# Input kept by key thirds in a space shared with the attention, with the attention's first loads issued during the value products

## The diff under test

The normalised input, high and low part, now lies in one space ordered by thirds of the positions, and the attention's keys, queries and values are laid over it: keys in the first third, queries and values behind. The value products run by thirds, both channel halves of a third after each other, and so do the units of the maxima, whose results are stored in three parts. As soon as a third has been used, SyncE issues loads into its space, while the value products go on: all keys after the first third; the first query block after the second; two of three groups of values after their stores. The units begin at slot 5 instead of 3. The two constant blocks that the attention kept or copied by VectorE are now set in the first stage (`k1`) or loaded by GpSimd's queue (`ka`) from a scratch copy. The stage no longer waits for its last stores; those who read them wait. The maxima are loaded for each of the five query blocks, instead of in two parts.

```diff
-FIRST_SLOT = 3
+FIRST_SLOT = 5
+def v_slot(m):
+    third, vh, i = m // VSLOTS3, m % VSLOTS3 // KT3, m % KT3
+    return vh, third * KT3 + i
...
+class Operands:
...
+        self.space = sb("space", [P, 2 * CT * S], F32R)
+        self.x = self.space.rearrange("p (j a c k) -> p j a c k", j=KG, a=2, c=CT)
...
+        self.k0 = part(0, 2 * S).rearrange("p (s k) -> p s k", s=2)
+        self.k1 = part(2 * S, 2 * S)[0:QROWS].rearrange("p (s k) -> p s k", s=2)
+        self.q0 = part(4 * S, 2 * S).rearrange("p (s k) -> p s k", s=2)
+        size, at = 2 * KG * QMAX, 6 * S
+        self.q1 = [part(at, size)[0:QROWS].rearrange("p (s j q) -> p s j q", s=2, j=KG)]
+        self.v = part(at + size, S).rearrange("p (t d) -> p t d", d=P)
...
 # prepare, SyncE
-                for p in range(2, PIECES0):
+                sp.wait_ge(hot_set, 2)
+                sp.dma_start(hotD, ka.bitcast(F32)[D:P, 0]).then_inc(shared.hot_stored, 16)
+                sp.dma_start(wvraw[D:QROWS].rearrange("p t n -> p (t n)"), hot_d).then_inc(hot_loaded, 16)
...
+                load_qa_when_free(2)
+                load_qa_when_free(3)
+                sp.wait_ge(v_product, VSLOTS3)
+                for g in range(3):
+                    for step in range(KL - 1):
+                        shared.load_kv(sp, 0, g, step)
+                store_max(0)
+                load_qa_when_free(4)
+                load_qa_when_free(5)
+                sp.wait_ge(v_product, 2 * VSLOTS3)
+                for step in range(QL):
+                    shared.load_q(sp, 0, 0, step)
+                sp.wait_ge(max_stored[0], 32)
+                shared.load_max(sp, 0, 0)
+                store_max(1)
+                for i in range(2):
+                    sp.wait_ge(v_stored[i], (2 * VSLOTS3 + KT3) // 2 * 16)
+                for g in range(2):
+                    shared.load_kv(sp, 0, g, KL - 1)
+                store_max(2)
...
 # prepare, ScalarE
-                for i in range(2):
-                    act.wait_ge(v_stored[i], VT // 2 * 16)
...
 # prepare, VectorE
+                    if m in (VSLOTS3 + 1, VSLOTS3 + 2):
+                        dve.wait_ge(hot_loaded, 3 * 16)
+                        nc.vector.tensor_copy(shared.k1[D:QROWS, m - VSLOTS3 - 1], wvraw[D:QROWS].rearrange("p t n -> p (t n)")
+                                              ).then_inc(shared.hot_set, 1)
...
 # attend, SyncE
-                sp.dma_start(stage[D:QROWS], hot_d).then_inc(hot_loaded, 16)
-                for step in range(KL - 1):
-                    load_kv(sp, 0, 0, step)
-                load_max(sp, 0, 0)
-                for step in range(QL):
-                    load_q(sp, 0, 0, step)
-                load_kv(sp, 0, 0, KL - 1)
-                sp.wait_ge(hot_set, 2)
-                sp.dma_start(stage[D:P], hot_max_d).then_inc(hot_loaded, 16)
-                sp.dma_start(ident[:], ident_d).then_inc(hot_loaded, 16)
-                for step in range(KL):
-                    load_kv(sp, 0, 1, step)
+                load_kv(sp, 0, 2, KL - 1)
...
-                        if c == 0 and 4 <= t < 8:
+                        if c == 0 and 4 <= t < 8 and not first:
                             for step in range(2 * (t - 4), min(2 * (t - 4) + 2, KL)):
                                 load_kv(sp, n, 2, step)
-                        if c == 0 and t == 10:
+                        if first and c == 0 and t == 0:
+                            sp.wait_ge(shared.first_max_stored[1], 32)
+                            load_max(sp, 0, 1)
+                        if c == 0 and 10 <= t < 10 + QC - QC_HALF:
                             if n:
                                 sp.wait_ge(max_stored[1], n * 32)
-                            load_max(sp, n, 1)
+                            else:
+                                sp.wait_ge(shared.first_max_stored[2], 32)
+                            load_max(sp, n, QC_HALF + t - 10)
...
 # attend, GpSimd
+                def load_hot(n, s):
+                    pool.dma_start(ka[n % 2].bitcast(F32)[D:P, s], hotD).then_inc(ka_loaded[s], 16)
+                pool.wait_ge(shared.hot_stored, 16)
+                for i in range(2):
+                    pool.wait_ge(shared.v_stored[i], VT // 2 * 16)
+                for third in range(THIRDS):
+                    pool.wait_ge(shared.first_max_stored[third], 32)
                 for s, slot in enumerate((1, 8)):
                     pool.wait_ge(scores, 2 * slot)
+                    load_hot(1, s)
                     for j in range(KG):
                         load_ka(pool, 1, s, j)
                     load_qa(pool, 1, s, 0)
...
 # attend, VectorE
-                dve.wait_ge(hot_loaded, 16)
-                for s in range(2):
-                    nc.vector.tensor_copy(k1[D:QROWS, s], stage[D:QROWS]).then_inc(hot_set, 1)
-                dve.wait_ge(hot_loaded, 3 * 16)
-                for i in range(2):
-                    for s in range(2):
-                        nc.vector.tensor_copy(ka[i][D:P, s], stage[D:P]).then_inc(hot_set, 1)
```

More of the change, by code:

```diff
@@ L59, with by_rows @@
 RI = 2
-def natural(ap):
-    return ap.rearrange("p (j h w) -> p h j w", j=KG, w=KW)
+def by_rows(ap):
+    return ap.rearrange("p j (h w) -> p h j w", w=KW)
 SLOTS = QC * KT
@@ L182 @@
 PIECES0 = 6
+THIRDS = 3
+UT0 = UNITS // THIRDS
+KT3 = KT // THIRDS
+VSLOTS3 = 2 * KT3
 HEAD_PIECES = PIECES0 // 2
@@ L212, in first_guests @@
         slots[FIRST_SLOT + u * (VT - FIRST_SLOT) // UNITS].append(("unit", u))
-    middle = next(m for m in range(VT) if ("unit", UNITS // 2 - 1) in slots[m])
-    slots[middle + 1].append(("turn", 0))
-    slots[VT - 1].append(("turn", 1))
+    for third in range(THIRDS):
+        last = next(m for m in range(VT) if ("unit", (third + 1) * UT0 - 1) in slots[m])
+        slots[min(last + 1, VT - 1)].append(("turn", third))
     return slots
@@ L221, with v_tile, __init__, sb @@
 FIRST_AT = {g: i for i, g in enumerate(FIRST_ORDER)}
+def v_tile(t):
+    return t // KG // IG * (KG * IG) + t % KG * IG + t // KG % IG
+QL, KL = 12, 7
+class Operands:
+    def __init__(self, nc, stack, qHL, kHL, vD, relH, relW, maxD):
+        def sb(name, shape, dt=F32):
+            return stack.enter_context(nc.sbuf_tensor(name, shape, dt, side="left"))
+        def sem(name):
+            return stack.enter_context(nc.semaphore("shared_" + name))
+        self.qHL, self.kHL, self.vD, self.relH, self.relW, self.maxD = qHL, kHL, vD, relH, relW, maxD
+        self.ident = sb("ident", [P, P])
+        with nc.sbuf_tensor("x_raw", [P, 2 * CT * S], F32, side="left") as raw:
+            self.xraw = raw.rearrange("p (j a c k) -> p j a c k", j=KG, a=2, c=CT)
+        self.space = sb("space", [P, 2 * CT * S], F32R)
+        self.x = self.space.rearrange("p (j a c k) -> p j a c k", j=KG, a=2, c=CT)
+        def part(at, size):
+            return self.space[:, at:at + size]
+        self.k0 = part(0, 2 * S).rearrange("p (s k) -> p s k", s=2)
[4 more added lines that the diff above has]
+        self.v = part(at + size, S).rearrange("p (t d) -> p t d", d=P)
+        at += size + S
+        for c in range(1, QC - 1):
+            self.q1.append(part(at, size)[0:QROWS].rearrange("p (s j q) -> p s j q", s=2, j=KG))
+            at += size
+        self.hot_set = sem("hot_set")
+        self.hot_stored = sem("hot_stored")
+        self.q_loaded = [sem(f"q_loaded{c}") for c in range(QC)]
+        self.kv_loaded = [sem(f"kv_loaded{g}") for g in range(3)]
+        self.max_loaded = [sem(f"max_loaded{i}") for i in range(2)]
+        self.v_stored = [sem(f"v_stored{i}") for i in range(2)]
+        self.first_max_stored = [sem(f"first_max_stored{i}") for i in range(THIRDS)]
+    def load_q(self, sp, n, c, step):
+        cols = slice(Q0[c], Q0[c] + QN[c])
+        s = step % 2
+        if step < 2:
+            src = self.qHL[n].rearrange("(s p) i q -> p s i q", s=2)[:, :, 0, cols]
+            dst = self.q0.bitcast(F32)[step * D:(step + 1) * D, :, cols]
+        elif step < 4:
+            src = every_group(self.qHL[n, s * D:(s + 1) * D, 1, cols])
+            dst = self.q1[c].bitcast(F32)[0:D, s]
+        elif step < 8:
+            part = step // 2 - 2
+            at = D + part * KW
+            src = self.relW[n, s, part].rearrange("(j k) q -> k j q", j=KG)[:, :, cols]
+            dst = self.q1[c].bitcast(F32)[at:at + KW, s]
+        else:
+            part = step // 2 - 4
+            at = D + 2 * KW + part * KR
+            src = every_group(self.relH[n, s, part, 0:KR, cols])
+            dst = self.q1[c].bitcast(F32)[at:at + KR, s]
+        sp.dma_start(dst, src).then_inc(self.q_loaded[c], 16)
+    def load_rows(self, sp, n, c, i, j, part, done):
+        cols = slice(Q0[c], Q0[c] + QN[c])
+        at = D + 2 * KW + part * KR
+        sp.dma_start(self.q1[c].bitcast(F32)[at:at + KR, :, j],
+                     self.relH[n, :, part].rearrange("s k q -> k s q")[i * KR:(i + 1) * KR, :, cols]).then_inc(done, 16)
+    def load_max(self, sp, n, c):
```

(90 more changed lines are left out.)

89 lines of the change are left out of this document (31 added, 58 removed).

## What the kernel has to compute

```python
# x: (2, 48, 48, 768) f32; 12 heads of 64; 2304 positions per image
x = x + attention(group_norm(x))     # layer 0
x = x + fourier_mix(group_norm(x))   # layer 1

def attention(x):
    q, k, v = split_heads(x @ qkv_w + qkv_b)
    rel_h = einsum('bhwc,hkc->bhwk', q, Rh)      # logits of rows
    rel_w = einsum('bhwc,wkc->bhwk', q, Rw)      # logits of columns
    logits = (q * scale) @ k.T + rel_h[..., :, None] + rel_w[..., None, :]
    return (softmax(logits) @ v) @ proj_w + proj_b

def fourier_mix(x):                              # rfft2, two-layer block MLP, softshrink, irfft2
    ...
```

## The kernel as it stood

| what | value |
|---|---|
| median of 3 runs | 2002.41 us (1991.97 to 2007.27) |
| the profiled execution's own time | 2000.74 us |
| its span, slowest core | 1999.0 us (cores 1968.4 to 1999.0) |
| PE busy | 1838.3 us, 92% |
| DVE busy | 1480.3 us, 74% |
| ACT busy | 770.1 us, 39% |
| POOL busy | 228.7 us, 11% |
| DMA moved | 241.03 MB, mean 121 GB/s |

### Its profile

The page is one execution under the profiler, slowest core; times in us unless marked ns, Lnnn a source line. Parts: engine busy times, 40 slices in busy tenths (PEclk is TensorE's granted clock), DMA queues, the critical chain, the costliest instruction groups (busy, mean ns, idle before and its releaser), DMA issues. The chain is left out here.

```text
span 1999.0 us, 29415 instructions; the slowest of 8 cores (1968.4 to 1999.0 us)
## 1 busy us (share of the span) xinstructions
PE 1838.3 (92%) x10734; PEld 1267.0 (63%) x10734; DVE 1480.3 (74%) x1789; ACT 770.1 (39%) x1471; POOL 228.7 (11%) x383
## 2 busy tenths in 40 slices
PE   2999999989947999999999999999999999999977
PEld 1877777889934556565655655555655565566657
DVE  5756564558835889899988998798989987666624
ACT  1544443100003434444444444444444444555431
POOL 0000000000001121212121211112111111111100
PEclk9998999999977999999999999999999999999988
DMA  5355465754367573635354534444453436332123
GB/s 181 117 151 165 136 157 151 217 136 104 86 120 154 130 146 86 158 97 132 97 131 112 133 95 109 124 113 114 103 149 90 110 90 160 102 105 61 36 58 110
DMA packets 191431, 241.03 MB, mean 121 GB/s; under 512 B 28435, under 2 KB 179575, under 8 KB 189063
## 3 DMA queue, kind: packets, MB, share of 16 engines
q1 hardware_dynamic: 161304, 197.33, 39.1%
q0 software_dynamic: 15104, 34.47, 6.9%
q10 hardware_dynamic: 14880, 7.35, 1.4%
HBM read 170.77 MB, written 68.27 MB: 120 GB/s over the span
## 5 line engine op out<-in xcount | busy, mean ns | idle before, releaser
L1420 ACT ACTIVATE attend_prob<-attend_s 128x480 f32<-128x480 f32 (+1 forms) x1080 | 540.2, 553 | 683.0 <-PE attend_s L1336 681.8
L1455 DVE TENSOR_REDUCE attend_part_max<-attend_guest 128x1 f32<-128x768 f32 x540 | 507.9, 951 | 126.3 <-PE attend_guest L1232 124.9
L1487 DVE TENSOR_TENSOR attend_prob_sum<-attend_prob_sum,attend_prob 128x960 f32<-128x960 f32 (+1 forms) x480 | 538.2, 1121 | 29.7 <-ACT attend_prob L1420 25.2
L1308 PE MATMUL attend_sum<-attend_prob,attend_v 128*64 128x480 f32 (+1 forms) x2160 | 482.9, 569 | 0.0
L1335 PE MATMUL attend_s<-attend_q_block,attend_k_block 128*128 128x480 f32 (+1 forms) x1080 | 417.6, 387 | 70.1 <-DMA attend_v<-v_scratch 38.0
L1336 PE MATMUL attend_s<-attend_q_block,attend_k_block 113*128 113x480 f32 (+1 forms) x1080 | 406.5, 376 | 0.0
L1232 PEld LDWEIGHTS attend_guest<-attend_ka,attend_qa 128*128 128x128 f32 x1080 | 183.6, 190 | 184.0 <-issue 108.5
L1232 PE MATMUL attend_guest<-attend_ka,attend_qa 128*128 128x384 f32 x1080 | 299.7, 365 | 0.1
L1335 PEld LDWEIGHTS attend_s<-attend_q_block,attend_k_block 128*128 128x128 f32 x1080 | 205.9, 191 | 138.1 <-issue 73.0
L1308 PEld LDWEIGHTS attend_sum<-attend_prob,attend_v 128*64 128x64 f32 x2160 | 134.3, 137 | 219.8 <-issue 135.4
L1336 PEld LDWEIGHTS attend_s<-attend_q_block,attend_k_block 113*128 113x128 f32 x1080 | 206.8, 191 | 13.7
(11 more groups left out here) (149 smaller groups left out, 1277.7 us busy)
## 6 DMA issues: line engine op xcount, KB each, us to landing
attend_q_block<-row_logits_scratch SPq DMA_DIRECT2D x720, 30.0 KB
attend_k_block<-k_split_scratch SPq DMA_DIRECT2D x108, 192.0 KB, 3.8
attend_q_block<-q_split_scratch SPq DMA_DIRECT2D x48, 360.0 KB
q_split_scratch<-prepare_qk_split SPq DMA_DIRECT2D x24, 480.0 KB, 3.7
k_split_scratch<-prepare_qk_split SPq DMA_DIRECT2D x48, 240.0 KB, 3.3
attend_q_block<-q_split_scratch SPq DMA_DIRECT2D x48, 240.0 KB
row_logits_scratch<-prepare_row_split SPq DMA_DIRECT2D x72, 144.0 KB, 3.1
column_logits_scratch<-prepare_column_split SPq DMA_DIRECT2D x12, 864.0 KB, 9.8
```

Of the source, the lines that this page charges most:

```text
L1308: mm = nc.tensor.matmul(psO[s * D:(s + 1) * D, 0:QN[c]], v[:, key_tile(t), s * D:(s + 1) * D], prob[:, (n * SLOTS + m) % NPB, s, 0:QN[c]], ...
L1420: nc.scalar.activation(prob[:, (n * SLOTS + m) % NPB, s, 0:QN[c]], psS[(2 * m + s) % NSB][:, 0:QN[c]], ACT.Exp).then_inc(exped, 1)
L1455: nc.vector.tensor_reduce(part_max[:, half, t, j:j + 1], psG[g][:, :, 0:HN], mybir.AxisListType.XY, ALU.max).then_inc(guest_read, 1)
L1487: nc.vector.tensor_tensor(sums, sums, prob[:, buf, :, 0:QN[c]], ALU.add).then_inc(added, 1)
```

## Forecast, written ahead of the run

The prediction took TensorE to bound the kernel where the change acts, full through the value products and then standing still. Its terms, -26 - 8 - 5 + 4 = -35 us, led from 2002.4 to about 1967 us, range 1953 to 1985.

## Timing with the edit

Change in run time: -0.74%.

The changed kernel takes 1985.79 us, median of 9 runs (1981.24 to 1987.53); the kernel before took 2002.31 us in 9 runs beside it. The ratio is 0.9926 (95% interval 0.9902 to 0.9950): faster by 0.7%, some 16 us between the medians (15 by the ratio) where 35 were forecast.

What follows compares the result with a forecast made beforehand.

Steps and rivals of the forecast that it cites:

- the term for the first queries: Maxima units starting two slots later: the 6.0 us wait for their first query pieces goes, 5 us gained.
- what was set against the gain: Costs of 4 us: VectorE's constant-row copies 1 to 2, GpSimd's longer loading 2, six more maxima issues a pair 1.
- the standstill itself: Between value products and attention: of TensorE's 29.02 us wait for the first score, 2 to 4 stay, 26 us go.
- the rows and the clock: After the stage boundary: clock stays up, rows no longer queue behind second and third key groups; 8 us gained.
- The strongest way to slower: SyncE's added issues make row logits late: six pairs wait 75 us instead of 31.4, about 2011 us; chance of slower 0.03.

## Review

### Why the prediction missed

The direction was right and the size was not: 35 us were forecast and about 16 measured. The kernel is faster because the standstill at the stage boundary, 26.8 us, is gone; it is faster by less than half of the forecast because the value products became 6.8 us longer, for the most part by the later start of the units (4.2 to 6.3 us where it was changed alone), and the later attention took 11.6 us more, of which 4.2 us are traced to constant rows that are now loaded (means of the eight cores). The mean core gained 10.5 us in the profiled executions, 24.5 us less than forecast: 11.8 us of that lie in the term for the first queries (5 us gained by forecast, 6.8 us lost), 3.2 us in the stretch after the boundary, and 10.3 us in what was set against the gain (4 us by forecast; 14.3 us in the start, the later blocks and the end); the standstill itself gave 0.8 us more than its term.

- That loading the first operands during the value products would remove 26 us of standstill between the stages held. The stop of TensorE before the first score fell from 29.0 to 1.8 us, and the mean of the cores from 28.5 to 1.7 us between last value bias and first score.
- That starting the units of the maxima two slots later would save 5 us was the step that failed. The wait of 6.0 us for the first queries did go, but the two more slots without units need the output buffers of the value products, of which there are two, and their stores lay among 3.5 MB of loads: one took 15.6 us to land. VectorE stood 12.56 us for it and TensorE 7.62 us (6.0 to 9.3 us on the eight cores), then 3.85 us more for the constant rows, which VectorE makes when the units begin and which so moved with them. The value products grew by 6.8 us. The stores were as late before the change, 14.2 and 13.4 us for the second and third tile; only the order of the work kept TensorE from waiting for them. The prediction asked only who would wait for the queries, not what would run in their place and what that needs. Put alone into the kernel before, the later start lengthened the value products by 6.3 us; with the old start put back in the changed kernel they were 4.2 us shorter; with four output buffers and the later start they fell from 167.2 to 155.3 us, and the kernel took 1977.3 us, though the stores there still took 13.3 to 16.0 us to land. So the late store, met by the later start, is the main cause within this stage, and the 5 us come once nobody waits for the store. The 2.6 us that stay with the old start (the constant-row copies and the moved loads are the candidates) were not taken apart.
- The Trainium skill, "DMA: Bandwidth & Descriptors", section "Queues, rings and completion order", says that each DMA engine takes turns, packet by packet, between the queues that have work for it. By that rule a small store behind no one in its own queue still shares the engines with a load of another queue. The trace agrees for the second part of the store's 15.6 us: from 423 to 432 us ScalarE's queue moved 518 packets and SyncE's 582. It does not for the first part: from 417.1 to 423 us none of the store's packets moved beside 314 of SyncE's queue, and what held them back is not shown.
- That the rows and the clock would give back 8 us after the boundary was too much. The first query block gained 4.8 us. From 380 to 700 us the row logits still stopped TensorE for 9.8 us (13.9 us before): the first of these stops, 0.66 us, came 6.8 us after the first score, the longest, 4.58 us, 12.5 us after it. Nor did the clock stay up once the long stop was gone: it was 0.74 at 580 to 600 us on the slowest core, and on six of the eight cores it fell within 1.6 us of the first score. That TensorE now merely asks sooner for rows that take as long as ever is a reading that was not tried.
- The 4 us set against the gain were far too little. Beside the value products, the other 29 blocks of the attention took 11.6 us more (mean of cores). One source is shown: GpSimd's queue now loads constant rows that VectorE had copied, and the 576 KB in the third block of the first pair made that block 4.2 us longer (48.3 to 52.5 us); with both such loads issued later in that pair, the block took 48.2 us again. The prediction had counted GpSimd's loads only ahead of the first unit.
- Two other sources are open. The first block of the last pair took 39.8 us before and 44.2 us after, longer on all eight cores, with more waits for row logits (5.3 us instead of 2.5, mean of cores). It was 40.6 us in the kernel before with the later start, and 41.9 to 43.7 us in the three edits of the changed kernel. The last block of the fourth pair took 37.9 us before and 40.4 us after, most of it on two cores. No run isolates either, and single blocks also moved between executions without a reason in their code: the last block of the third pair took 41.8 us in the kernel before and 38.3 us in the one that differs from it only in the later start.
- The strongest way to slower, late rows in every pair, did not come: in the second pair the blocks stayed within 0.6 us of before, and over the whole span the slowest core waited 29.3 us for row logits instead of 31.4. Six more issues of maxima a pair cost nothing that can be seen there.

### What to carry to other kernels

When a wait for a load is hidden by moving its consumer later, look at what runs in the place of the consumer and which buffers it turns over; if their stores share the DMA engines with the load, the wait moves to the stores. Look for such stores in the profile before the change: late ones that nobody waits for yet show there as long times to landing. A deeper output buffer can then be worth more than another order: two more buffers turned +6.8 us into -5.1 us here. And a constant block that is loaded by DMA instead of copied on an engine is not free merely because its queue is idle: a load of 576 KB cost one block 4.3 us here, and the two loads issued later cost two other blocks 2.7 us together.

### What the runs showed of the hardware that was not expected

On six of the eight cores a stop of 1.8 us at the stage boundary was followed by a stretch at the lower of TensorE's two clock levels. The timeline of the changed kernel there (PE, slowest core):

```profile
579.81 0.38 PE L1423 MATMUL attend_s<-space 113*128 113x480 f32 x1
...
580.03 0.38 PE L1422 MATMUL attend_s<-space 128*128 128x480 f32 x1
...
580.47 0.60 PE L1422 MATMUL attend_s<-space 128*128 128x480 f32 x1
...
580.87 0.60 PE L1423 MATMUL attend_s<-space 113*128 113x480 f32 x1
...
581.26 0.61 PE L1422 MATMUL attend_s<-space 128*128 128x480 f32 x1
```

The first score matmuls start 0.22 us apart, those from 580.47 us on 0.40 us, the pace of 1.2 GHz beside that of 2.4 for 480 columns; the level fell a microsecond after TensorE had begun again. On the two other cores, with the same stop of 1.8 us, it held for 9 us. The windows of one of them (core 5, first score at 575.03 us):

```profile
575.03:584.06 9.03, 6.10 (x24) 3.10 (x24) 3.11 (x3) 4.88 (x9) 3.56 (x7) 1.00 0.90 209
584.06:590.89 6.83, 3.86 (x10) 1.94 (x12) 1.52 (x2) 1.14 (x2) 0.00 (x0) 0.50 0.55 142
```

There the granted clock was 1.00 in the first window and 0.50 in the second; it fell during a stop of 4.4 us for row logits. In the kernel before, after 29 us without work, the matmuls at 598.64 to 602.24 us also started 0.40 us apart. So shortening the stop by 27 us did not keep the clock up on most cores.
